# Softmax row tiles of 32 queries from each of four heads instead of 128 queries of one head, and V projected last

**Profile.** One profiled execution on the slowest core, in us unless ns is written; L12 is line 12 of the kernel. 1 busy time (PEld: TensorE's weight loads), 2 busy tenths in 40 slices (PEclk: granted clock), 3 DMA queues, 4 the chain that ended last, 5 costly groups with the idle time before them and its releaser, 6 DMA issues.

```text
span 1105.8 us, 16928 instructions
## 1 busy us (share of the span) xinstructions
PE 1043.2 (94%) x5272; PEld 836.7 (76%) x5272; DVE 834.2 (75%) x1640; ACT 626.4 (57%) x1175; POOL 562.9 (51%) x440
## 2 busy tenths in 40 slices
PE   6899999999989999999999999999999999999887
PEld 5667887878868787878877788787887878787675
DVE  6988768787767877787776876778777887768765
ACT  3444666556645566456654566555665556655554
POOL 2856644485354754467354664448535574446100
PEclk9999999999999999999999999999999999999999
DMA  6010100011000110001100011000110010000000
GB/s 201 29 29 20 49 29 1 1 30 39 29 3 1 58 36 4 2 20 39 39 1 3 20 49 29 1 1 27 42 29 1 1 58 20 1 11 20 9 21 19
DMA packets 33679, 28.22 MB, mean 26 GB/s; under 512 B 1840, under 2 KB 26928, under 8 KB 33584
## 3 DMA queue, kind: packets, MB, share of 16 engines
q1 hardware_dynamic: 32336, 25.43, 7.4%
q10 hardware_dynamic: 1248, 1.62, 0.4%
HBM read 24.95 MB, written 2.10 MB: 24 GB/s over the span
## 4 chain that ended last, share of the span: by engine, by line
PE 74%; DVE 15%; issue 6%; ACT 3%; DMA 0%; DVEq 0%; ACTq 0%
PE turn L1149 11%; PE ctx L1178 6%; PE proj L1009 6%; PE proj L1011 6%; PE proj L1010 6%; PE ctx L1182 6%; PE ctx L1180 6%; PE score L1037 5%; PE score L1039 5%; PE score L1038 5%; DVE probs L718 4%; PE ctx L981 4%; PE ctx L982 4%; PE ctx L983 4%; DVE neg_max L703 2%
## 5 line engine op out<-in xcount | busy, mean ns | idle before, releaser
L681 DVE TENSOR_TENSOR pT_lo<-turn,pT_hi 128x512 fp32r<-128x512 f32 x288 | 195.7, 689 | 119.8 <-ACT pT_hi L633 116.7
L551 ACT ACTIVATE probs<-score,neg_max 128x128 f32<-128x128 f32 (+7 forms) x256 | 189.6, 741 | 142.6 <-DVE neg_max L703 137.6
L633 ACT ACTIVATE pT_hi<-turn 128x512 fp32r<-128x512 f32 x288 | 168.0, 596 | 146.9 <-PE turn L1149 144.8
L1149 PE MATMUL turn<-ident,probs 128*128 128x128 f32 x1152 | 173.2, 278 | 30.3 <-DVE probs L718 16.4
L703 DVE TENSOR_REDUCE neg_max<-score 128x1 f32<-128x128 f32 (+7 forms) x256 | 194.0, 758 | 8.8
L440 POOL TENSOR_TENSOR rot<-rot,sin_sb 128x512 f32<-128x512 f32 x75 | 103.0, 1373 | 191.6 <-ACT rot L535 191.6
L1149 PEld LDWEIGHTS turn<-ident,probs 128*128 128x128 f32 x1152 | 130.7, 140 | 90.9 <-DVE pT_lo L681 34.5
L1009 PE MATMUL proj<-xT_hi,w_hi 128*128 128x512 f32 x372 | 153.6, 413 | 8.0 <-DVE straight L691 5.7
L437 POOL TENSOR_TENSOR straight<-straight,cos_sb 128x512 f32<-128x512 f32 x30 | 41.6, 1388 | 213.0 <-ACT rot L544 213.0
L1011 PE MATMUL proj<-xT_hi,w_lo 128*128 128x512 f32 x372 | 146.3, 393 | 0.0
L1010 PE MATMUL proj<-xT_lo,w_hi 128*128 128x512 f32 x372 | 146.2, 393 | 0.0
(11 more groups left out here) (96 smaller groups left out, 1900.7 us busy)
## 6 DMA issues: line engine op xcount, KB each, us to landing
wo_stage<-wo SPq DMA_DIRECT2D x32, 256.0 KB, 3.2
w_stage<-wq SPq DMA_DIRECT2D x32, 256.0 KB, 2.8
acc<-x SPq DMA_DIRECT2D x4, 512.0 KB, 6.2
w_stage<-wk SPq DMA_DIRECT2D x8, 256.0 KB, 3.0
w_stage<-wv SPq DMA_DIRECT2D x8, 256.0 KB, 3.4
out<-acc SPq DMA_DIRECT2D x8, 256.0 KB, 2.0
cos_sb<-cos_t ACTq DMA_DIRECT2D x1, 512.0 KB, 6.7
sin_sb<-sin_t ACTq DMA_DIRECT2D x1, 512.0 KB, 7.6
```

The costliest lines, as they stand in the source:

```text
L551: act.activation(probs[:, h, 0:w], score_ps[h % 2][:, b:b + w], ACT.Exp, bias=neg_max[:, h:h + 1], accum_out=row_sum[:, h:h + 1]).then_inc ...
L681: return dve.tensor_tensor(out_lo, src_ps, hi.bitcast(F32), ALU.subtract)
L1149: last = pe.transpose(turn_ps[(PRE_TURNS + u) % 2][:, h * P:(h + 1) * P], probs[:, h, t * P:(t + 1) * P], ident[:])
```

**Starting point.**

- median of 3 runs: 1106.37 us (1106.25 to 1111.36)
- the profiled execution: span 1105.8 us
- TensorE busy: 1043.2 us, 94% of the span
- VectorE busy: 834.2 us, 75%
- ScalarE busy: 626.4 us, 57%
- GpSimd busy: 562.9 us, 51%
- mask added to a score tile (L701), VectorE: 256 of 128x128, mean 295 ns

**Computes.**

```python
q = _rope(xn @ Wq + bq)          # 32 heads of 128
k = _rope(xn @ Wk + bk)          # 8 heads; v = xn @ Wv + bv
scores = einsum('bgrsd,bgtd->bgrst', qg, k) / sqrt(128)
scores = where(tril, scores, finfo.min)
ctx    = einsum('bgrst,bgtd->bgrsd', softmax(scores), v)
out    = x + ctx @ Wo + bo + 2 * sum_h low_h(xn) B_h * 8 * softmax(xn @ Wr + br)_h
```

**Modification.** A score tile k (0 to 3) now holds queries 32k to 32k + 31 of the block of 128, for all four heads, 32 partitions to a head. Its keys end at the last one that these queries may see, so it is i x 128 + (k + 1) x 32 wide instead of (i + 1) x 128, and the least of 256 columns to a matmul is gone; only at i = 4 are the matmuls as wide as before. The mask is added to the last 32 columns alone, and maximum, exponential and scaling take the narrower width. Rows of probabilities are placed so that they end in the last block of the tile, whose columns beyond 32(k + 1) are set to zero once. Q is stored with the 32 queries of each head side by side, and the context, whose columns now come in the order of tile and head, is put back in the order of heads as it is split. A tile needs all four heads of Q, so Q is projected ahead of V; in the prelude the first scores stand behind the last head of Q and the transposes of the low-rank part.

```diff
-K_UNIT, V_UNIT, Q_UNIT = 0, 1, 2
+K_UNIT, Q_UNIT, V_UNIT = 0, 1, 1 + R
+SUB = P // R
+CONSTS = 2 + R - 1 + R
...
-V_TURN = 6
+V_TURN = NT
...
-STAGED_UNITS = (K_UNIT, Q_UNIT + 1)
-V_TURN_STEPS = (1, 5)
+STAGED_UNITS = (K_UNIT, Q_UNIT + 2)
+V_TURN_STEPS = (3, 7)
...
+def row_start(i):
+
+    return S - (i + 1) * P
+
+
+def row_width(i, k):
+
+    return i * P + (k + 1) * SUB
+
+
 def score_base(i):
 
     return P if i == NT // 2 else 0
 
 
-def score_parts(i):
-
+def score_parts(i, k):
 
     half = NT // 2
     if i < half:
-        return [(0, max(2, i + 1))]
-    cut = half - (i == half)
-    return [(0, cut), (cut, i + 1)]
-
-
-def key_blocks(t, gl, first, end):
+        return [(0, row_width(i, k))]
+    if i == half:
+        return [(0, (half - 1) * P), (half - 1, 2 * P)]
+    return [(0, HALF), (half, row_width(i, k) - HALF)]
+
+
+def key_columns(t, gl, first, width):
 
     half = NT // 2
+    j, slot = first % half, half_slot(gl, first // half)
+    if j * P + width <= HALF:
+        return t[:, slot, j * P:j * P + width]
     blocks = t.rearrange("p s (b t) -> p (s b) t", t=P)
-    places = [half_slot(gl, j // half) * half + j % half for j in range(first, end)]
-    step = places[1] - places[0]
-    return blocks[:, places[0]:places[-1] + 1:step, :]
+    here, there = slot * half + j, half_slot(gl, 1) * half
+    return blocks[:, here:there + 1:there - here, :]
...
-        qT_hi = sb("qT_hi", [P, R, S], F32R)
-        qT_lo = sb("qT_lo", [P, R, S], F32R)
+        qT_hi = sb("qT_hi", [P, S // SUB, R, SUB], F32R)
+        qT_lo = sb("qT_lo", [P, S // SUB, R, SUB], F32R)
...
+        tri = sb("tri", [P, SUB])
...
+            for k in range(R - 1):
+                pool.memset(probs[:, k, S - P + (k + 1) * SUB:S], 0.0).then_inc(consts_done, 1)
+            pool.wait_ge(consts_done, CONSTS - R)
+            for h in range(R):
+                rows = slice(h * SUB, (h + 1) * SUB)
+                pool.tensor_copy(tri[rows, :], mask[rows, rows]).then_inc(consts_done, 1)
+            pool.wait_ge(consts_done, CONSTS)
...
             def exp_head(it, ls, h):
                 n = it * (STEPS * R) + ls * R + h
-                w = (ls % NT + 1) * P
+                i = ls % NT
+                a, b, w = row_start(i), score_base(i), row_width(i, h)
                 act.wait_ge(max_done, n + 1)
-                b = score_base(ls % NT)
-                act.activation(probs[:, h, 0:w], score_ps[h % 2][:, b:b + w], ACT.Exp, bias=neg_max[:, h:h + 1],
+                act.activation(probs[:, h, a:a + w], score_ps[h % 2][:, b:b + w], ACT.Exp, bias=neg_max[:, h:h + 1],
                                accum_out=row_sum[:, h:h + 1]).then_inc(exps, 1)
...
             def normalise(it, ls, h):
                 n = it * (STEPS * R) + ls * R + h
-                w = (ls % NT + 1) * P
+                a, w = row_start(ls % NT), row_width(ls % NT, h)
                 act.wait_ge(inv_done, n + 1)
-                act.activation(probs[:, h, 0:w], probs[:, h, 0:w], ACT.Copy,
+                act.activation(probs[:, h, a:a + w], probs[:, h, a:a + w], ACT.Copy,
                                scale=row_inv[:, h:h + 1]).then_inc(probs_sem(ls, h), 1)
...
-                    act.activation(ctx_hi[:], ctx_ps[:, :], ACT.Copy).then_inc(ctx_hi_done, 1)
+                    act.activation(in_heads(ctx_hi[:, :]), of_row_tiles(ctx_ps[:, :]), ACT.Copy).then_inc(ctx_hi_done, 1)
...
             def row_max(it, ls, h):
 
                 n = it * (STEPS * R) + ls * R + h
-                w = (ls % NT + 1) * P
+                w = row_width(ls % NT, h)
                 dve.wait_ge(scored, n + 1)
                 o = score_ps[h % 2][:, score_base(ls % NT):score_base(ls % NT) + w]
-                dve.tensor_tensor(o[:, w - P:w], o[:, w - P:w], mask[:], ALU.add).then_inc(masked, 1)
+                dve.tensor_tensor(o[:, w - SUB:w], o[:, w - SUB:w], tri[:], ALU.add).then_inc(masked, 1)
...
-                lo_part(ctx_lo[:], ctx_ps[:, :], ctx_hi[:]).then_inc(ctx_lo_done, 1)
+                lo_part(in_heads(ctx_lo[:, :]), of_row_tiles(ctx_ps[:, :]), in_heads(ctx_hi[:, :])).then_inc(ctx_lo_done, 1)
...
-                if i % (NT // 2) == 0:
-
-                    pe.wait_ge(roped, rope_index(it, gl, i // (NT // 2), Q_UNIT + h) + 1)
-                q_hi, q_lo = qT_hi[:, h, i * P:(i + 1) * P], qT_lo[:, h, i * P:(i + 1) * P]
+                if i % (NT // 2) == 0 and h == 0:
+
+                    pe.wait_ge(roped, rope_index(it, gl, i // (NT // 2), Q_UNIT + R - 1) + 1)
+                q_hi, q_lo = (t[:, i * R + h].rearrange("p h s -> p (h s)") for t in (qT_hi, qT_lo))
                 base = score_base(i)
-                for first, last_block in score_parts(i):
-                    m = (last_block - first) * P
+                for first, m in score_parts(i, h):
                     o = score_ps[h % 2][:, base + first * P:base + first * P + m]
-                    k_hi, k_lo = (key_blocks(t, gl, first, last_block) for t in (kT_hi, kT_lo))
+                    k_hi, k_lo = (key_columns(t, gl, first, m) for t in (kT_hi, kT_lo))
                     pe.matmul(o, q_hi, k_hi, start=True, stop=False)
                     pe.matmul(o, q_hi, k_lo, start=False, stop=False)
                     last = pe.matmul(o, q_lo, k_hi, start=False, stop=True)
...
             first_job(K_UNIT)
             gate_in(2)
             turn_x(4)
-            first_job(V_UNIT)
+            first_job(Q_UNIT)
             gate_in(3)
             turn_x(5)
-            first_job(Q_UNIT)
+            first_job(Q_UNIT + 1)
+            gate_in(4)
+            turn_x(6)
+            first_job(Q_UNIT + 2)
+            gate_in(5)
+            turn_x(7)
+            gate_in(6)
+            first_job(Q_UNIT + 3)
+            gate_in(7)
+            first_job(V_UNIT)
...
-            pe.wait_ge(low_read, 2 * NT)
-            score(0, 0, 0)
-            score(0, 0, 1)
-            pe.wait_ge(turn_lo, PRE_TURNS)
...
+            pe.wait_ge(low_read, 2 * NT)
+            score(0, 0, 0)
+            score(0, 0, 1)
...
+                    a = row_start(i)
...
-                                                probs[:, h, t * P:(t + 1) * P], ident[:])
+                                                probs[:, h, a + t * P:a + (t + 1) * P], ident[:])
```

More of the change, by code:

```diff
@@ L102, in rope_index @@
 def rope_index(it, gl, c, unit):
-    return it * (2 * (UNITS - 1) * PAIR) + 2 * (UNITS - 1) * gl + (UNITS - 1) * c + max(0, unit - 1)
+    return it * (2 * (UNITS - 1) * PAIR) + 2 * (UNITS - 1) * gl + (UNITS - 1) * c + unit
 def is_ahead(it, gl, c):
@@ L137, in x_turn @@
 def x_turn(n):
-    return n + (n >= V_TURN)
+    return n
 def block_local(ls, t):
@@ L265, in build, with low_of @@
         aw_sb = sb("aw_sb", [P, KT, ER + E])
[L267 to L270, removed]
+        xn = probs[:, 0:2, 0:HID]
+        xT_f = probs[:, 2:4, 0:HID].rearrange("p b (k t) -> p b k t", k=KT)
+        low_rows = probs[:, 0:3, HID:HID + 3 * ER]
+        bt_sb = probs[:, 3, HID:2 * HID]
+        bo_sb = vT[:, :]
+        def low_of(n):
+            return low_rows[:, n // 3, n % 3 * ER:(n % 3 + 1) * ER]
         lowT = w_stage.rearrange("p s n t -> p (s n) t")
-        bt_sb = vT[:, :]
         score_ps = [ps("score0", [P, S]), ps("score1", [P, S])]
@@ L351, in split_dst, with in_row_tiles, in_heads, of_row_tiles @@
             if unit == K_UNIT:
-                return kT_hi[:, half_slot(gl, c), :], kT_lo[:, half_slot(gl, c), :]
-            h = unit - Q_UNIT
-            return qT_hi[:, h, c * HALF:(c + 1) * HALF], qT_lo[:, h, c * HALF:(c + 1) * HALF]
+                return tuple(t[:, half_slot(gl, c), :].rearrange("p (b s) -> p b s", s=SUB) for t in (kT_hi, kT_lo))
+            tiles = slice(c * (HALF // SUB), (c + 1) * (HALF // SUB))
+            return qT_hi[:, tiles, unit - Q_UNIT, :], qT_lo[:, tiles, unit - Q_UNIT, :]
+        def in_row_tiles(t):
+            return t.rearrange("p (b s) -> p b s", s=SUB)
+        def in_heads(t):
+            return t.rearrange("p (h k s) -> p k h s", k=R, h=R)
+        def of_row_tiles(t):
+            return t.rearrange("p (k h s) -> p k h s", k=R, h=R)
         @block.sync
@@ L359, in load_unit @@
             def load_unit(g, u):
-                view = w_v[min(u, Q_UNIT)]
-                col = g * (R * D) + (u - Q_UNIT) * D if u >= Q_UNIT else g * D
+                is_q = Q_UNIT <= u < Q_UNIT + R
+                view = w_v[Q_UNIT if is_q else u]
+                col = g * (R * D) + (u - Q_UNIT) * D if is_q else g * D
                 sp.dma_start(w_stage[:, u % 2], view[:, :, bass.ds(col, D)]).then_inc(w_loaded[u % 2], 16)
@@ L383, in _ @@
                 load_unit(0, u)
-            sp.wait_ge(turned, V_TURN + 1)
             sp.dma_start(bt_sb, b_t).then_inc(bt_loaded, 16)
@@ L443, in rope @@
                 pool.wait_ge(cos_done, n + 1)
-                pool.tensor_tensor(hi, straight[:, b], rot[:, b], ALU.add).then_inc(rope_hi, 1)
```

(85 more changed lines are left out.)

**Outcome.** Slower: a run takes 2.2% more time than it did.

The changed kernel took 1133.49 us (median, 1132.56 to 1135.07) beside 1108.83 us for the kernel before: ratio 1.0225, 95% interval 1.0202 to 1.0248. It is 2.2% slower. (The kernel before was measured again beside it, hence 1108.83 and not 1106.37 us.)

What follows compares the result with a forecast made beforehand. TensorE was taken to bound the kernel, with 74% of the chain of waits (VectorE 15%). Savings of 14.5 us on TensorE and 5.5 on VectorE, less 3 for the prelude, made 17 us less: 1089 us, range 1078 to 1127.

Steps and rivals of the forecast that it cites:

- a longer prelude: In the prelude, first scores wait for all of Q and V's projection moves behind it: 3 us more.
- both had slack: Strided writes of Q and of the context could slow GpSimd and VectorE, though both have slack; no size given.
- TensorE's gain: Narrower score matmuls, at 0.44 ns a column, save 19.6 us on TensorE, 14.5 us of it on the path.
- The rival: Float32r score matmuls under 256 columns run at float32 pace, 1.67 ns a column: about 1124 us; chance of slower 0.33.
- the work that the narrower masks and maxima save VectorE: Narrower masks and row maxima save 38 us of VectorE's work over 256 tiles, 15% on the path: 5 to 6 us.
- A transpose: Transposes stay as they are, as do V and Wo products; no change in time.
- the strided context copy: Strided writes of the context, like those of Q, could slow GpSimd and VectorE; no size given.
- The wait for all four heads of Q: In the prelude, the first scores now wait for all of Q; counted within the 3 us put against the gains.

**Why the prediction was wrong.**

**The main cause.** Projecting V last puts the first head of Q where V was, and a head of Q has rotary work on GpSimd that V has not. In steps 1 and 5 of each group that work now runs while VectorE scales the rows of probabilities, and the scalings that it meets last until after GpSimd's operation has ended: in step 5 columns 736, 256 and 512 took 1.73, 1.17 and 1.57 us, where 768, 256 and 512 had taken 0.62, 0.35 and 0.48. TensorE waits for those rows before it transposes them, 24.1 us in all instead of 16.4. With GpSimd's work held until the scaling was done, and nothing else changed, these scalings took 0.60, 0.35 and 0.48 us, the wait was 16.7 us and the kernel took 1115.34 us instead of 1133.49: 18 of the 24.7 us (17 by the ratios). The prediction set only a longer prelude against the gains, priced VectorE's work by its old durations and said of GpSimd and VectorE that both had slack. It had no term for a Q head's GpSimd work in V's old time slot, and that is the step that failed.

The rule behind it stands in the Trainium skill, "SBUF — State Buffer", section "Who interferes with whom": VectorE and GpSimd share a pair of ports to SBUF, and a scaling of this kind can need both pairs, so that whichever of the two engines comes second is held until the other's instruction ends. The trace agrees in that each scaling grew by 0.8 to 1.1 us, none by more than one GpSimd operation of 1.3 us, and ended 0.15 to 0.40 us after such an operation, by its width; and in that the row maximum, which reads PSUM, kept its time (1092 ns for 896 columns in both kernels). In one point it does not: the scaling that began at 278.58 us was held although GpSimd's operation began 0.04 us after it and kept its 1.29 us; the recorded start may be that of the wait, which the trace doesn't tell apart.

**TensorE's gain was mis-sized.** The prediction drew the cost of a score matmul, 0.44 ns a column, straight down to 32 columns and booked 19.6 us, of which 14.5 on the path. Below 256 columns the cost stays at 0.11 us start to start: 0.11 for 32 and for 224 columns. So steps 0, 1 and 5 save nothing, and the rest is four steps of eight at 0.25 us, 8 us, on a chain where VectorE often ends last. With the score matmuls alone given back their width the kernel took 1137.89 us instead of 1133.49: the term was 4.4 us.

An estimate from the Trainium skill, "TensorE: Matmul & The Clock Gate", section "LDWEIGHTS (loading the stationary operand)", comes to the same floor: its 1/1.2 ns per column of weights makes 107 ns for 128 columns, and each of these matmuls has a weight load of its own. By that figure the floor of 0.11 us would be the load. At the full clock the trace agrees in the spacing: the loads of three narrow score matmuls start 0.11 us apart, at 601.29, 601.40 and 601.52 us, though each is recorded as 0.19 us long. In a stretch at 1.2 GHz it does not: there loads and matmuls both start 0.21 us apart, and what is measured is what counts. No run here separates the load from other causes of the floor.

**The rival was wrong too, though its time, 1124 us, lay nearer.** It had float32r matmuls under 256 columns fall to the pace of float32, taken as 1.67 ns a column from four matmuls in 3.42 us. No such fall exists: 224 columns cost what 256 do. And the row its price came from, four float32 matmuls in 3.42 us from 53.26 us on, was misread in two ways. It was taken at the lower clock: the granted clock has a mean of 0.55 over just these 3.42 us, and the window from 45 to 60 us of the kernel before has it too:

```profile
45.00:60.00 15.00, 11.39 (x33) 6.56 (x34) 13.02 (x25) 3.94 (x11) 11.71 (x10) 0.77 0.01 2
```

And what the row counts are instructions, of which a float32 matmul of this program has two: the trace has 16 for the eight matmuls of this line. A little later, at the full clock, two instructions cost 0.86 us. That is one matmul of 512 columns, so 1.67 ns a column: the two misreadings cancel, and the price was right by luck.

```profile
57.77 0.86 PE score L1125 x2
```

**The prelude was put at 3 us and cost 10.8.** TensorE's waits in it come to 26 us instead of 16, and they name the parts. V's projection was taken out of its PSUM buffer by ScalarE alone. The first head of Q, which has that buffer now, is taken out by VectorE too, at 31.24 us, and TensorE waits 3.3 us for that. The transposes of V, now at the end with nothing beside them, wait 4.3 us; the low-rank transposes wait 2.9 us instead of 1.5, behind gates that VectorE begins 6.4 us later; and the first context product waits 4.5 us instead of 0.7, since the splitting of Wo's rows had been moved behind the scaling. A wait of 1.9 us for the second head of Q is gone. In the kernel before the waits that bear on this were:

```profile
PE score L1037 <- POOL qT_lo L448: 1.9, 1, 1.9
...
PE score L1111 <- DVE probs L891: 1.5, 1, 1.5
PE ctx L1178 <- DVE pT_lo L681: 0.7, 1, 0.7
```

The wait of the first context product was undone by itself, by splitting those rows early: 1127.41 us instead of 1133.49. That also took the lower clock out of the stretch right behind it, 75 to 90 us. The others were read from the trace and not undone.

**What held.** The prediction put the work that the narrower masks and maxima save VectorE at 38 us, and they took 38.4 us less. What that is worth in time, put at 5.5 us, is known only as a bound: against a kernel with V last and the old tiles (1145.06 us) the row tiles save 11.6 us, 4.4 of them are the matmuls, and the 7 us left also hold the narrower exponential and scaling. A transpose took nearly what it had (280 ns for 278), and the strided context copy the same (ScalarE 599 ns in both). The wait for all four heads of Q cost nothing in the passes. With both moves, the held embedding and the early rows, the kernel took 1112.44 us, ratio 1.0029 (1.0017 to 1.0042): the two account for 21 of the 24.7 us. The row tiles' own gain is spent elsewhere: the first context copy is still 6.9 us later than in the kernel before, and step 3, with V's transposes in it, is still 0.4 us longer in each of the eight groups.

**What to carry to other kernels.**

When units of work change places, ask of each engine what the newcomer brings into that time slot, also of engines with half their time idle: here GpSimd, 51% busy, cost VectorE 3 us in step 5 by being busy at the wrong moment. The remedy was one wait on an engine that had time. And a cost per column is good only inside the widths that the trace has; take what lies below its narrowest row as a floor until a run shows otherwise, and read the granted clock of a stretch before pricing anything by a row of it.

**What the runs showed of the hardware.**

- A float32r matmul with 128 columns of weights costs 0.11 us start to start at any moving width from 32 to 256, and 0.44 ns for each of its columns above that (0.13 us for 288, 0.23 for 512). In the window from 45 to 60 us of the changed kernel, where the clock was at 1.2 GHz for much of the time (mean 0.64, and 0.50 from 58.5 to 60.5 us), the same floor was 0.21 us:

```profile
45.00:60.00 15.00, 7.82 (x30) 6.13 (x29) 12.45 (x18) 4.02 (x6) 9.76 (x7) 0.64 0.00 1
```

```profile
58.99 0.38 PE L1077 MATMUL score<-kT_hi,qT_hi 128*128 128x32 f32 x1
59.21 0.38 PE L1078 MATMUL score<-kT_lo,qT_hi 128*128 128x32 f32 x1
```

- VectorE's scaling from SBUF to SBUF has two durations: 0.48 us for 512 columns with GpSimd idle, 1.57 with GpSimd at work, where it ends 0.28 us after GpSimd's operation. The mean of a group hides it. In the kernel before, steps 3 and 7 already paid it: its 32 scalings of 512 columns in step 3 took 1219 ns in the mean, and those of 768 columns 1568 ns in step 7 where they took 621 in step 5.
- The order of a few VectorE operations in the prelude changed the granted clock of the stretch from 75 to 90 us (0.77 against 1.00), which begins with TensorE idle, for 4.5 us in all in the one kernel and 0.7 in the other.
